# Condition row loaded first, last quotient in halves, and a last attention group whose norm sums, mixes and outputs are interleaved

## The chip, the core and the metric

The kernel runs on one core of a Trainium2 chip. Its time is the device time of one execution in microseconds (us); lower is better. Engines are named as in the profile: PE (TensorE, matrix multiply), DVE (VectorE), ACT (ScalarE), POOL (GpSimd), SP (SyncE, here only issuing transfers). Each engine works through its own instructions in order and waits on counters (semaphores) that other engines raise.

## The reference

Two layers, each an attention part and a mixture-of-experts part (MoE), each part fed through a "condition" gate. `x` is 4 x 256 x 256 (sequences, positions, channels).

```python
x = x + attn0(cond(x, f, f, w, u, cond_512), ...)    # gated delta rule, 16 key heads, 32 value heads of 128
x = x + ffn0(cond2(x, f, f, ...), ...)               # MoE, 64 experts
x = x + attn1(cond3(...), ...)                       # mixer
x = x + ffn1(cond4(...), ...)                        # MoE, 8 experts

# cond: bidirectional decaying sums along the positions
tf = sigmoid(sum(time_emb, -1))                      # time_emb is cond_512, one row for each sequence
decay = exp(-exp(w)) * (0.5 + 0.5 * tf)
a, b = a * decay + ek_t * v_t, b * decay + ek_t      # forward and reverse, ek = exp(min(k, 30))
out = sigmoid(r) * num / max(den, 1e-8) * (0.8 + 0.2 * tf)

# end of attn0, core being the delta rule's result for each value head
out = core * rsqrt(mean(core * core, -1) + EPS) * norm_w
out = out * silu(z)
return out.reshape(B, S, VAL_DIM) @ w_out
```

## The kernel before

All 1024 positions (4 sequences) stand along the free axis, channels on the 128 partitions in two tiles (c = 0, 1). 512 positions are a "half". The program has four phases; the change touches the first (`front_part` and `delta_phase`) and, through its end, the border to the MoE phase.

**Front part** (`front_part`). It computes `cond` into `rT`, the input of all projections. `least(c)` caps `f` on DVE (L209), `least_own(c)` caps `f + u` (L212); ACT makes exponentials of both: `into_bank(c)` (L151, into PSUM), `into_own(c)` (L154, L156). The row `cond` is summed on DVE (L245, `tsum`), ACT takes its exponential `es`, and four tiny DVE instructions (L250 to L253) turn it into the decay factors `fac`, which the scans (L217) need. `tout` (L258) is another tiny one. A scan over one tile is four DVE instructions, one for each sequence, from PSUM. POOL forms the numerators' and denominators' own terms meanwhile: three 128x1024 `tensor_tensor` for each c (L135, L137, L138) as soon as ACT has both exponentials, then L142. `quotient(c)` (L236 to L238) writes `rT`; the projections on PE wait for it by `r_ready`, ACT evicts the first of them (L820), and DVE convolves (L1082).

**Attention** (`delta_phase`). Eight groups g of four value heads. A group ends in eight units n (value head v = n // 2, half h = n % 2). For a unit PE runs `mix` (L626, L628), ACT squares it, POOL adds `qsq` (`add`, L1325, raises `sum_ready`), PE sums over the partitions with a matmul of ones (`rms`, the "norm sum", L541), ACT takes logarithm and exponential (`root`, L886 and L888), DVE scales (`normalize`, L1119, raises `og_ready`), and the product with the SiLU gate `zs` follows ("gating"; POOL's `multiply`, L1330, raises `gated`). `output` (L549) multiplies the gated values by `wo`; an output tile u = 2c + h takes the four heads of one half, so that a group has 16 output matmuls on PE. For groups 0 to 6 these run inside the next group, beside its Gram matrices; DVE adds them to `xT` (`add_output`, L1100). For the last group they stand behind everything else on PE, tile by tile, and the sums go to the border.

The order of every engine is written out by hand. In the last group PE's order before is: mix n, then norm sum n-2; from n = 4 on a mix waits for normalization n-4, which frees its PSUM bank (four banks in rotation, two for norm sums). ACT's order is: square n, root n-2. POOL's is: add n, multiply n-2. DVE inverts triangular blocks before that (`outer` and subtractions, L1209 to L1230), which PE waits for, and two `add_output` of the group before stand inside and behind it.

**Border.** For each quarter of `xT` DVE adds the last output sums (`add_quarter`, L1427), ACT takes a sigmoid (L1408) and DVE multiplies by the gate (L1418). PE's first MoE matmuls (L1801) wait for the two quarters of the first half.

Of the kernel before, what the change touches and what calls it, by code (L numbers as in the profile page):

```python
# [7 lines left out]
ALU = mybir.AluOpType  # L8
# [54 lines left out]
def front_part(a, env, keep, room):  # L63
# [43 lines left out]
    def sync(sp):  # L107
        sp.dma_start(f[:, 0, :], a["fT"][0:P, :]).then_inc(f_in[0], 16)
# [35 lines left out]
    def scalar(act):  # L144
        act.dma_start(wu[:], a["wu"]).then_inc(wu_in, 16)
        act.dma_start(cond, a["cond"].partition_broadcast(P)).then_inc(cond_in, 16)
# [58 lines left out]
    def vector(dve):  # L205
# [27 lines left out]

        def quotient(c):
# [4 lines left out]

        dve.wait_ge(f_in[0], 16)  # L240
# [16 lines left out]
        scan(0, df, ek, 1).then_inc(fwd_ready, 1)  # L257
        dve.tensor_scalar(tout[:], tf, -0.2, -0.8, ALU.mult, ALU.add).then_inc(tout_ready, 1)  # L258
# [15 lines left out]
        quotient(1)  # L274
# [58 lines left out]
def delta_phase(nc, ctx, a, env, keep):  # L333
# [105 lines left out]

    def m_diag(v, k):  # L440
        return by_tile[:, v * B + k // 2, k % 2, 2 * P:3 * P]
# [7 lines left out]
    def sync(sp):  # L449
# [20 lines left out]
        def group(g, first, last):  # L470
# [17 lines left out]
            sp.wait_ge(tr_ready, g * TURNS + 2)  # L488
            sp.dma_start(wo[:], a["wo"][ds(g, 1), :, :, :].rearrange("o p v n -> (o p) v n")).then_inc(wo_in, 16)
# [18 lines left out]
    def tensor(pe):  # L508
# [29 lines left out]
        def rms(g, n):  # L538

            pe.wait_ge(sum_ready, g * NU + n + 1)  # L540
            pe.matmul(banks[6 + n % 2][:], ones[:], sq[:, n % 3, :], start=True, stop=True).then_inc(rms_full, 1)  # L541
# [79 lines left out]
        def mix(g, n):  # L621
            v, h = n // NH, n % NH
            b = banks[2 + n % 4]
# [6 lines left out]
            last.then_inc(mix_full, 1)  # L630

        def group(g, first, last_group):
# [122 lines left out]

            for n in range(NU):
# [5 lines left out]
                if n >= 2:  # L762
                    if n >= 4:
                        pe.wait_ge(ln_done, g * NU + n - 3)
                    elif not last_group:
                        pe.wait_ge(lk_done, p * GK + n - 1)
                    else:
                        pe.wait_ge(out_added, g * 4 + n - 3)
                    rms(g, n - 2)
                if not last_group and n >= 1:  # L770
# [6 lines left out]
            if not last_group:  # L777
                project_v(p, NU - 1)
# [9 lines left out]
        pe.wait_ge(front["r_ready"], 2)  # L788
        for n in range(2):
            half(0, n, 1)  # L790
# [14 lines left out]
        for u in (0, 2, 1, 3):  # L805
            if u < 2:
                pe.wait_ge(og_ready, NG * NU - 1 + u)
            else:
                pe.wait_ge(ln_done, NG * NU - 3 + u)
            for v in range(GV):  # L810
# [1347 lines left out]
```

## Time and profile before

| | |
|---|---|
| median of 3 runs | 1457.3 us (1453.5 to 1460.29) |
| profiled execution, its own time | 1452.27 us |
| its span, first to last instruction | 1450.5 us |
| PE busy | 1365.4 us, 94% of the span |
| DVE busy | 1079.7 us, 74% |
| ACT busy | 853.9 us, 59% |
| POOL busy | 462.1 us, 32% |
| mean granted PE clock | 0.990 of full |

The span is measured from the first to the last instruction; the execution's own time has 1.8 us more around it. A busy PE is not a PE at its peak, since the ends of matmuls are modelled. One fp32 matmul of the program often has two records in the trace, so that "x2" beside a norm sum is one norm sum. SPq and ACTq in a row are the parts of SP and ACT that issue transfers.

### The profile page before, as it was taken

The numbers are of one execution on the slowest core, as the hardware profiler recorded it, in microseconds if no ns is written. First come the engines' busy times: TensorE is split into PE (matmuls) and PEld (weight loads), VectorE is DVE, ScalarE is ACT, GpSimd is POOL, SyncE is SP. The second block draws the span as 40 slices with busy tenths as digits, with TensorE's granted clock in tenths as the row PEclk, the third lists the DMA queues.
The fourth block names the chain that finished last, engine by engine and source line by source line (L and its number), as shares of the span: only waits on it lengthen the run. The fifth ranks groups of instructions, "written<-read, shape, count | busy, mean of one in ns | idle before, by whom it ended". The sixth has DMA issues, their size and how long they took to land.

```text
span 1450.5 us, 22073 instructions
## 1 busy us (share of the span) xinstructions
PE 1365.4 (94%) x7888; PEld 767.7 (53%) x7888; DVE 1079.7 (74%) x2468; ACT 853.9 (59%) x1745; POOL 462.1 (32%) x375
## 2 busy tenths in 40 slices
PE   0879999999999999999999999988999999999998
PEld 0534754754664574575475476475444444444443
DVE  8898899889789889989988988955599675613000
ACT  4577677678578667767767857755533333212432
POOL 5151161161153135116116115215064343200432
PEclk9999999999999999999999999979999999999999
DMA  3120030030021022003003002102283444100220
GB/s 108 43 94 16 16 124 9 8 116 22 17 76 62 17 66 73 16 16 123 16 2 124 15 17 77 33 17 94 69 232 101 117 128 117 59 0 0 78 97 29
DMA packets 39092, 88.70 MB, mean 61 GB/s; under 512 B 5384, under 2 KB 25352, under 8 KB 37840
## 3 DMA queue, kind: packets, MB, share of 16 engines
q1 hardware_dynamic: 38704, 87.23, 19.5%
q8 instruction: 62, 1.02, 0.3%
q14 instruction: 38, 0.31, 0.1%
q10 hardware_dynamic: 288, 0.14, 0.0%
HBM read 84.77 MB, written 2.59 MB: 60 GB/s over the span
## 4 chain that ended last, share of the span: by engine, by line
PE 68%; DVE 18%; ACT 8%; issue 3%; DMA 2%; POOL 1%; DVEq 0%; ACTq 0%; SPq 0%; POOLq 0%
PE bank L512 13%; PE bank L1812 12%; PE bank L1790 11%; PE bank L1911 5%; DVE m L1179 5%; PE bank L611 4%; PE bank L626 4%; DVE m L1183 3%; PE bank L574 3%; PE bank L541 3%; DVE conv L1082 3%; PE bank L606 2%; PE bank L617 2%; PE bank L628 2%; ACT conv L834 2%
## 5 line engine op out<-in xcount | busy, mean ns | idle before, releaser
L1082 DVE SCALAR_TENSOR_TENSOR conv<-bank,taps,conv 128x510 f32<-128x510 f32 x366 | 270.4, 743 | 27.7 <-ACT conv L820 18.4
L512 PE MATMUL bank<-rT,wf 128*128 128x512 f32 x512 | 253.8, 611 | 6.9 <-DVE conv L1093 4.1
L1662 POOL TENSOR_TENSOR ffn_weighted<-ffn_relu,ffn_wide 128x512 f32<-128x512 f32 x96 | 128.7, 1374 | 299.9 <-DMA ffn_wide<-ffn_shares 148.0
L1812 PE MATMUL bank<-ffn_weighted,feat 128*128 128x512 f32 x400 | 186.8, 595 | 3.8 <-POOL ffn_weighted L1662 3.8
L1790 PE MATMUL bank<-rT,feat 128*128 128x512 f32 x400 | 187.4, 595 | 0.0
L1325 POOL TENSOR_TENSOR sq<-sq,qsq 128x512 f32<-128x512 f32 x64 | 82.9, 1296 | 270.3 <-ACT sq L1008 269.6
L1673 ACT ACTIVATE ffn_relu<-bank 128x512 f32<-128x512 f32 x100 | 59.6, 596 | 182.3 <-PE bank L1790 182.3
L512 PEld LDWEIGHTS bank<-rT,wf 128*128 128x128 f32 x512 | 89.5, 191 | 87.9 <-issue 73.7
L1812 PEld LDWEIGHTS bank<-ffn_weighted,feat 128*128 128x128 f32 x400 | 76.0, 190 | 100.1 <-issue 98.2
L1790 PEld LDWEIGHTS bank<-rT,feat 128*128 128x128 f32 x400 | 76.0, 191 | 93.9 <-issue 93.1
L574 PE MATMUL bank<-rT,wz 128*128 128x512 f32 x256 | 115.3, 604 | 8.9 <-DVE m L1183 6.1
L549 PE MATMUL bank<-zs,wo 128*128 128x512 f32 x256 | 119.9, 595 | 3.0 <-DVE m L1183 3.0
L820 ACT ACTIVATE conv<-bank,taps 128x512 f32<-128x512 f32 x122 | 84.1, 712 | 47.2 <-PE bank L512 46.7
L1427 DVE TENSOR_TENSOR xT<-xT,bank 128x512 f32<-128x512 f32 x16 | 10.6, 685 | 130.4 <-PE bank L1812 112.7
L1330 POOL TENSOR_TENSOR zs<-zs,rs 128x512 f32<-128x512 f32 x64 | 81.7, 1277 | 62.4 <-DVE rs L1119 61.7
L1372 POOL COPY t<-tmp 32x1024 f32<-32x1024 f32 x16 | 16.5, 1030 | 265.3 <-DVE tmp L1239 264.8
L1209 DVE TENSOR_TENSOR tmp<-mt,rs 128x126 f32<-128x126 f32 (+35 forms) x488 | 99.3, 243 | 1.2 <-DVE mt L1200 0.5
L1343 POOL TENSOR_TENSOR z<-z,mask 128x512 f32<-128x512 f32 x64 | 81.1, 1277 | 43.0 <-DMA z<-decay_rows 41.3
L1179 DVE SCALAR_TENSOR_TENSOR m<-bank,ccol,z 128x512 f32<-128x512 f32 x128 | 94.6, 739 | 0.2
L574 PEld LDWEIGHTS bank<-rT,wz 128*128 128x128 f32 x256 | 48.7, 193 | 74.0 <-issue 62.7
L626 PE MATMUL bank<-m,z 128*128 128x256 f32 x256 | 77.8, 386 | 2.6 <-DVE rs L1119 2.5
L865 ACT ACTIVATE z<-z,gcol 128x256 f32<-128x256 f32 x128 | 63.4, 495 | 23.4 <-POOL z L1343 23.2
(235 smaller groups left out, 2612.0 us busy)
## 6 DMA issues: line engine op xcount, KB each, us to landing
z<-decay_rows SPq DMA_DIRECT2D x64, 384.0 KB, 4.0
ffn_wide<-ffn_shares SPq DMA_DIRECT2D x64, 256.0 KB, 5.3
feat<-in_L_chunks_dram SPq DMA_DIRECT2D x25, 512.0 KB, 4.2
wf<-in_wf_dram SPq DMA_DIRECT2D x8, 1024.0 KB, 4.9
wz<-in_wz_dram SPq DMA_DIRECT2D x8, 512.0 KB, 3.6
wo<-in_wo_dram SPq DMA_DIRECT2D x8, 512.0 KB, 3.8
ffn_wide<-ffn_shares SPq DMA_DIRECT2D x8, 512.0 KB, 4.0
m<-in_fT_dram SPq DMA_DIRECT2D x2, 512.0 KB, 5.1
```

Source lines behind the costliest of these rows:

```text
L512: ins = pe.matmul(banks[bank_of(p, n)][:], wf[:, c, ORDER[n // NH], :], rT[:, c, halves(n % NH)], start=(c == 0), stop=(c == CT - 1))
L549: ins = pe.matmul(banks[b][:], wo[:, v, c * P:(c + 1) * P], zs[:, v, halves(h)], start=(v == 0), stop=(v == GV - 1))
L574: last = pe.matmul(banks[n % 4][:], wz[:, c, v, :], rT[:, c, halves(h)], start=(c == 0), stop=(c == CT - 1))
L626: pe.matmul(b[:, i * T:(i + 1) * T], z[:, v, 2 * s, :], m[:, v * B + s, 0:T], start=True, stop=False, skip_group_check=True)
L820: act.activation(conv[:, n % HF, :], banks[bank_of(p, n)][:], ACT.Copy, scale=taps[:, ORDER[n // NH], KS - 1:KS]).then_inc(conv0_ready, 1)
L1082: dve.scalar_tensor_tensor(acc[:, :, k:], src[:, :, 0:T - k], taps[:, ORDER[n // NH], KS - 1 - k:KS - k], acc[:, :, k:], ALU.mult, ALU.add ...
L1179: dve.scalar_tensor_tensor(to[:, 0:2 * T].rearrange("p (a i) -> p a i", a=2), banks[b0][:].rearrange("p (a i) -> p a i", a=2), ccol[:, v, ...
L1209: return t, dve.tensor_tensor(t, mt[:, j, rows].unsqueeze(2).to_broadcast([P, n, j + 1]), inv[:, j, 0:j + 1].unsqueeze(1).to_broadcast([P, ...
L1325: pool.tensor_tensor(out, out, qsq[:, n // 4, halves(n % NH)], ALU.add).then_inc(sum_ready, 1)
L1662: pool.tensor_tensor(hw[:, j, u, :], h2[:, j, u, :], wide[:, j, u // NH % BLOCKS, halves(u % NH)], ALU.mult).then_inc(weighted, 1)
L1790: last = pe.matmul(banks[u][:], chunk[:, slot, c, t * P:(t + 1) * P], rT[:, c, halves(h)], start=(c == 0), stop=(c == CT - 1))
L1812: last = pe.matmul(banks[4 + 2 * c + h][:], chunk[:, slot, CT + t, c * P:(c + 1) * P], of, start=start, stop=stop, skip_group_check=True)
```

## The change

1. **Front.** The transfer of the row `cond` moves from ACT's queue, behind `wu`, to the front of SP's queue. DVE sums it before anything else; ACT takes `es` before `into_bank(0)`. `least(1)` and `least_own(1)` move from before the decay factors to behind the first scan.
2. **Quotient in halves.** For c = 1 the three quotient instructions run on one half after the other; PE's second projection half for n = 0 waits for the first half of `rT` alone, for n = 1 for the second.
3. **Last group on PE** (`last_mixes`). Three PSUM banks for mixes (0 to 2), one for norm sums (3), four for output tiles (4 to 7). The order is: norm sum n-3, a wait for normalization n-3, mix n, output matmuls of unit n-4; then the last three norm sums with outputs between them.
4. **Last group, other engines.** The gating runs on DVE (`gated_last`, behind each normalization) and not on POOL; the table for logarithm and exponential is loaded before the triangular stage and not behind the second square; the two `add_output` of tiles 2 and 3 move from the triangular inversion to behind `merged64`; SP's load of `wo` waits for the group before by `out_full`, since those adds no longer stand ahead of it.

```diff
     def sync(sp):
+        sp.dma_start(cond, a["cond"].partition_broadcast(P)).then_inc(cond_in, 16)
         sp.dma_start(f[:, 0, :], a["fT"][0:P, :]).then_inc(f_in[0], 16)
...
     def scalar(act):
         act.dma_start(wu[:], a["wu"]).then_inc(wu_in, 16)
-        act.dma_start(cond, a["cond"].partition_broadcast(P)).then_inc(cond_in, 16)
...
-        into_bank(0)
         act.wait_ge(tsum_ready, 1)
         act.activation(es, tsum, ACT.Exp, scale=-1.0).then_inc(decay_exps, 1)
+        into_bank(0)
...
+        def quotient_by_halves(c):
+            dve.wait_ge(rec_ready, 2 * c + 2)
+            step.need(step.n)
+            for h in range(NH):
+                x, y = df[:, c, halves(h)], db[:, c, halves(h)]
+                step(dve.tensor_tensor(x, x, y, ALU.mult))
+                step(dve.scalar_tensor_tensor(x, x, 2.0, y, ALU.subtract, ALU.mult))
+                dve.tensor_tensor(rT[:, c, halves(h)], nf[:, c, halves(h)], x, ALU.mult).then_inc(r_ready, 1)
...
+        dve.wait_ge(cond_in, 16)
+        dve.reduce_sum(tsum, cond, AX_X).then_inc(tsum_ready, 1)
         dve.wait_ge(f_in[0], 16)
         least(0)
         dve.wait_ge(wu_in, 16)
         least_own(0)
-        dve.wait_ge(cond_in, 16)
-        dve.reduce_sum(tsum, cond, AX_X).then_inc(tsum_ready, 1)
-        dve.wait_ge(f_in[1], 16)
-        least(1)
-        least_own(1)
...
         scan(0, df, ek, 1).then_inc(fwd_ready, 1)
+        dve.wait_ge(f_in[1], 16)
+        least(1)
+        least_own(1)
         dve.tensor_scalar(tout[:], tf, -0.2, -0.8, ALU.mult, ALU.add).then_inc(tout_ready, 1)
...
-        quotient(1)
+        quotient_by_halves(1)
...
+    def mix_bank(g, n):
+        return banks[n % 3 if g == NG - 1 else 2 + n % 4]
+
+    def rms_bank(g, n):
+        return banks[3 if g == NG - 1 else 6 + n % 2]
...
             sp.wait_ge(tr_ready, g * TURNS + 2)
+            if last:
+                sp.wait_ge(out_full, g * 4)
...
+        def last_mixes(g):
+
+            def outputs(n):
+                for c in range(CT):
+                    u = c * NH + n % NH
+                    output(g, u, 4 + u, n // NH)
+
+            for n in range(NU):
+                if n < 4:
+                    pe.wait_ge(evicted, g * EVICTS + 16 + n + 1)
+                if n >= 3:
+                    pe.wait_ge(ln_done, g * NU + n - 3)
+                    rms(g, n - 3)
+                    pe.wait_ge(og_ready, g * NU + n - 2)
+                mix(g, n)
+                if n == 4:
+                    pe.wait_ge(out_added, g * 4)
+                if n >= 4:
+                    outputs(n - 4)
+            for n in range(NU - 3, NU):
+                pe.wait_ge(ln_done, g * NU + n)
+                rms(g, n)
+                outputs(n - 1)
+            outputs(NU - 1)
...
-        pe.wait_ge(front["r_ready"], 2)
-        for n in range(2):
+        for n in range(NH):
+            pe.wait_ge(front["r_ready"], 2 + n)
             half(0, n, 1)
...
-        for u in (0, 2, 1, 3):
-            if u < 2:
-                pe.wait_ge(og_ready, NG * NU - 1 + u)
-            else:
-                pe.wait_ge(ln_done, NG * NU - 3 + u)
-            for v in range(GV):
-                output(NG - 1, u, 4 + u, v)
...
+            if last_group:
+                act.preload_act_table_set("natural_log_exp_and_others")
...
+        def gated_last(g, n):
+
+            out = zs[:, n // NH, halves(n % NH)]
+            dve.wait_ge(og_ready, g * NU + n + 1)
+            dve.tensor_tensor(out, out, rs[:, n % 3, :], ALU.mult).then_inc(gated, 1)
...
-                if j == 16 and not first:
+                if j == 16 and not first and not last_group:
                     add_output(g - 1, 2, 6)
...
+            if last_group:
+                add_output(g - 1, 2, 6)
+                add_output(g - 1, 3, 7)
...
                     normalize(g, n - 1)
+                    if last_group:
+                        gated_last(g, n - 1)
...
-                if n >= 2:
+                if n >= 2 and g < NG - 1:
                     multiply(g, n - 2)
```

PE, last group, before: one unit from the middle (mixes are L626 and L628, norm sums L541, the counters waited for in brackets) and the end of the group with its first output tile (L549).

```order
L541 MATMUL bank<-sq,ones 128x512 [waits sum_ready,out_added]
L626 MATMUL bank<-m,z 128x256 [waits og_ready]
L628 MATMUL bank<-m,z 128x128
L626 MATMUL bank<-m,z 128x256
L628 MATMUL bank<-m,z 128x128
...
L541 MATMUL bank<-sq,ones 128x512 [waits sum_ready,ln_done] x3
L549 MATMUL bank<-zs,wo 128x512 [waits gated,wo_in,og_ready]
L549 MATMUL bank<-zs,wo 128x512 [waits gated] x3
```

PE, last group, in the changed kernel: a unit from the middle and the end of the group (mixes are now L643 and L645, norm sums L558, outputs L566).

```order
L558 MATMUL bank<-sq,ones 128x512 [waits sum_ready,ln_done]
L643 MATMUL bank<-m,z 128x256 [waits og_ready]
L645 MATMUL bank<-m,z 128x128
L643 MATMUL bank<-m,z 128x256
L645 MATMUL bank<-m,z 128x128
L566 MATMUL bank<-zs,wo 128x512 [waits gated] x2
...
L558 MATMUL bank<-sq,ones 128x512 [waits sum_ready,ln_done]
L566 MATMUL bank<-zs,wo 128x512 [waits gated] x2
L558 MATMUL bank<-sq,ones 128x512 [waits sum_ready,ln_done]
L566 MATMUL bank<-zs,wo 128x512 [waits gated] x4
```

In both the norm sum right ahead of mix n is that of unit n-3. The mix waited for normalization n-4, whose norm sum stood one mix further up; now it waits for normalization n-3, whose norm sum is the one right ahead. Two output matmuls follow each mix from n = 4 on, and four stand at the end where there were sixteen.

DVE, start of the program, before (L209 and L212 are the caps, L245 the row's sum, L217 the scans).

```order
L209 TENSOR_SCALAR m<-m 128x1024
L212 TENSOR_SCALAR m<-m,wu 128x1024
L245 TENSOR_REDUCE front_small<-mt 128x4
L209 TENSOR_SCALAR m<-m 128x1024
L212 TENSOR_SCALAR m<-m,wu 128x1024
L250 TENSOR_SCALAR front_small<-front_small 128x4
...
L253 TENSOR_TENSOR fac<-front_small 128x16
L217 SCALAR_TENSOR_TENSOR z<-fac,bank 128x256 x4
L258 TENSOR_SCALAR tout<-front_small 128x4
L217 SCALAR_TENSOR_TENSOR zs<-fac,bank 128x256 x4
```

The same place in the changed kernel (L250 is now the row's sum, L267 `tout`).

```order
L250 TENSOR_REDUCE front_small<-mt 128x4
L209 TENSOR_SCALAR m<-m 128x1024
L212 TENSOR_SCALAR m<-m,wu 128x1024
L256 TENSOR_SCALAR front_small<-front_small 128x4
...
L259 TENSOR_TENSOR fac<-front_small 128x16
L217 SCALAR_TENSOR_TENSOR z<-fac,bank 128x256 x4
L209 TENSOR_SCALAR m<-m 128x1024
L212 TENSOR_SCALAR m<-m,wu 128x1024
L267 TENSOR_SCALAR tout<-front_small 128x4
L217 SCALAR_TENSOR_TENSOR zs<-fac,bank 128x256 x4
```

The row's sum moved to the front, and the second pair of caps moved behind the first scan, so that with `tout` three short instructions stand together there.

## Rows read from the trace of the kernel before

**Rows 1.** Chain of waits, end of the first layer's attention: start us, us, work.

```profile
992.99 1.27 POOL zs L1330
994.26 1.23 POOL sq L1325
...
1004.11 13.82 PE bank L549 x32
...
1018.19 1.97 PE bank L1801 x16
```

**Rows 2.** PE timeline there: start us, us, line, op, out<-in, xcount [idle before].

```profile
980.93 0.60 PE L626 MATMUL bank<-m,z 128*128 128x256 f32 x2
...
984.86 1.02 PE L541 MATMUL bank<-sq,ones 128*128 128x512 f32 x2
...
992.97 0.70 PE L626 MATMUL bank<-m,z 128*128 128x256 f32 x2 [1.37 <-DVE rs L1119]
...
994.38 1.02 PE L541 MATMUL bank<-sq,ones 128*128 128x512 f32 x2
995.24 0.59 PE L626 MATMUL bank<-m,z 128*128 128x256 f32 x2
...
997.69 0.70 PE L626 MATMUL bank<-m,z 128*128 128x256 f32 x2
```

**Rows 3.** ACT timeline there, one root (logarithm, exponential).

```profile
995.50 0.69 ACT L886 ACTIVATE rs<-bank,cols 128x512 f32<-128x512 f32 x1 [0.32 <-PE bank L541]
996.22 0.63 ACT L888 ACTIVATE rs<-rs 128x512 f32<-128x512 f32 x1
```

**Rows 4.** DVE timeline: an output add, a normalization, border multiplies.

```profile
941.55 0.67 DVE L1100 TENSOR_TENSOR xT<-xT,bank 128x512 f32<-128x512 f32 x1
...
996.88 0.75 DVE L1119 SCALAR_TENSOR_TENSOR rs<-bank,norm_w,rs 128x512 f32<-128x512 f32 x1 [3.06 <-ACT rs L888]
...
1011.71 1.48 DVE L1418 TENSOR_TENSOR rT<-conv 128x512 f32<-128x512 f32 x2
```

**Rows 5.** DVE and POOL timelines, first group: a capped copy beside POOL.

```profile
85.94 1.37 DVE L1134 TENSOR_SCALAR slice<-slice,wu 128x256 f32<-128x256 f32 x1
...
85.90 1.26 POOL L1336 TENSOR_TENSOR conv<-conv,zs 128x506 f32<-128x506 f32 x1 [1.05 <-DVE conv L1093]
```

**Rows 6.** DVE and POOL timelines, MoE stage: scans beside multiplies.

```profile
1060.21 1.68 DVE L1509 TENSOR_TENSOR_SCAN late_fwd_den<-late_now,late_exps 128x256 f32<-128x256 f32 x1
...
1050.95 12.01 POOL L1662 TENSOR_TENSOR ffn_weighted<-ffn_relu,ffn_wide 128x512 f32<-128x512 f32 x8 [43.26 <-DMA ffn_wide<-ffn_shares]
```

**Rows 7.** Timeline, start of the program, all engines.

```profile
0.74 0.39 SPq L108 DMA_DIRECT2D m<-in_fT_dram  x1
...
4.57 0.69 DVE L209 TENSOR_SCALAR m<-m 128x1024 f32<-128x1024 f32 x1 [4.57 <-DMA m<-in_fT_dram]
...
5.30 1.03 ACT L151 ACTIVATE bank<-m 128x1024 f32<-128x1024 f32 x1
...
9.36 0.16 DVE L250 TENSOR_SCALAR front_small<-front_small 128x4 f32<-128x4 f32 x1
...
10.19 2.42 DVE L217 TENSOR_TENSOR_SCAN z<-fac,bank 128x256 f32<-128x256 f32 x4
...
10.40 2.35 POOL L135 TENSOR_TENSOR m<-m 128x1024 f32<-128x1024 f32 x1 [7.63 <-ACT m L156]
...
12.69 2.41 DVE L217 TENSOR_TENSOR_SCAN zs<-fac,bank 128x256 f32<-128x256 f32 x4
```

**Rows 8.** Timeline, end of the front part.

```profile
46.28 1.23 DVE L238 TENSOR_TENSOR rT<-z 128x1024 f32<-128x1024 f32 x1
...
49.61 4.52 DVE L1082 SCALAR_TENSOR_TENSOR conv<-bank,taps,conv 128x510 f32<-128x510 f32 x6 [2.01 <-ACT conv L820]
```

**Rows 9.** Clock in the MoE stage: one of --windows, and the PE timeline.

```profile
1053.20:1056.60 3.40, 3.40 (x5) 1.33 (x4) 3.33 (x3) 0.00 (x0) 3.40 (x4) 0.50 1.05 237
...
1052.36 2.90 PE L1812 MATMUL bank<-ffn_weighted,feat 128*128 128x512 f32 x4 [1.94 <-POOL ffn_weighted L1662]
```

More of the change, by code:

```diff
@@ L540, in rms @@
             pe.wait_ge(sum_ready, g * NU + n + 1)
-            pe.matmul(banks[6 + n % 2][:], ones[:], sq[:, n % 3, :], start=True, stop=True).then_inc(rms_full, 1)
+            pe.matmul(rms_bank(g, n)[:], ones[:], sq[:, n % 3, :], start=True, stop=True).then_inc(rms_full, 1)
         def output(g, u, b, v):
@@ L622, in mix @@
             v, h = n // NH, n % NH
-            b = banks[2 + n % 4]
+            b = mix_bank(g, n)
             for i in range(2):
@@ L753, in group @@
                 solve(v, 1)
+            if last_group:
+                last_mixes(g)
+                return
             for n in range(NU):
@@ L764, in group @@
                         pe.wait_ge(ln_done, g * NU + n - 3)
-                    elif not last_group:
+                    else:
                         pe.wait_ge(lk_done, p * GK + n - 1)
-                    else:
-                        pe.wait_ge(out_added, g * 4 + n - 3)
                     rms(g, n - 2)
-                if not last_group and n >= 1:
+                if n >= 1:
                     project_v(p, n - 1)
@@ L776, in group @@
             rms(g, NU - 2)
-            if not last_group:
-                project_v(p, NU - 1)
+            project_v(p, NU - 1)
             pe.wait_ge(ln_done, g * NU + NU - 2)
@@ L804, in tensor @@
         groups(pe, group)
-        for u in (0, 2, 1, 3):
-            if u < 2:
-                pe.wait_ge(og_ready, NG * NU - 1 + u)
-            else:
-                pe.wait_ge(ln_done, NG * NU - 3 + u)
-            for v in range(GV):
-                output(NG - 1, u, 4 + u, v)
     def scalar(act):
@@ L885, in root @@
             act.wait_ge(rms_full, g * NU + n + 1)
-            act.activation(rs[:, n % 3, :], banks[6 + n % 2][:], ACT.Ln, scale=1.0 / HD, bias=EPSQ).then_inc(ln_done, 1)
+            act.activation(rs[:, n % 3, :], rms_bank(g, n)[:], ACT.Ln, scale=1.0 / HD, bias=EPSQ).then_inc(ln_done, 1)
             act.wait_ge(ln_done, g * NU + n + 1)
@@ L1007, in group @@
                 act.wait_ge(mix_full, g * NU + n + 1)
-                act.activation(sq[:, n % 3, :], banks[2 + n % 4][:], ACT.Square).then_inc(sq_ready, 1)
+                act.activation(sq[:, n % 3, :], mix_bank(g, n)[:], ACT.Square).then_inc(sq_ready, 1)
                 if n >= 2:
@@ L1014, in group @@
                     take_silu(6 + n)
-                if n == 1:
+                if n == 1 and not last_group:
                     act.preload_act_table_set("natural_log_exp_and_others")
@@ L1118, in normalize @@
             r = rs[:, n % 3, :]
-            dve.scalar_tensor_tensor(r, banks[2 + n % 4][:], norm_w[:, 0:1], r, ALU.mult, ALU.mult).then_inc(og_ready, 1)
+            dve.scalar_tensor_tensor(r, mix_bank(g, n)[:], norm_w[:, 0:1], r, ALU.mult, ALU.mult).then_inc(og_ready, 1)
+        def gated_last(g, n):
+            out = zs[:, n // NH, halves(n % NH)]
+            dve.wait_ge(og_ready, g * NU + n + 1)
+            dve.tensor_tensor(out, out, rs[:, n % 3, :], ALU.mult).then_inc(gated, 1)
         def slice_part(k, u):
@@ L1239, in group @@
             dve.transpose(invU.rearrange("p n c -> p c n"), inv.rearrange("p i c -> p c i")).then_inc(tr_ready, 1)
-            if not first:
+            if not first and not last_group:
                 add_output(g - 1, 3, 7)
@@ L1288, in group @@
                     normalize(g, n - 1)
+                    if last_group:
+                        gated_last(g, n - 1)
                 fill(HF + n)
@@ L1309, in vector @@
         normalize(NG - 1, 7)
+        gated_last(NG - 1, 7)
     def last_sum(dve, k):
@@ L1384, in group @@
                     hide(g + 1, n + AHEAD - NU)
-            for n in (NU - 2, NU - 1):
-                multiply(g, n)
+            if g < NG - 1:
+                for n in (NU - 2, NU - 1):
+                    multiply(g, n)
         for g in range(NG):
```

## The prediction

> **What bounds the kernel now.** I read the page's chain of waits first, then the timelines of the three stretches that the change touches, and windows for the clock.
>
> The last attention group, from its first mix at 980.93 [rows 2] to the first MoE matmul at 1018.19 [rows 1], takes 37.26 us. In the chain two things fill it. From 992.99 on POOL's gating and adding take turns, 1.27 and 1.23 us each [rows 1], and PE waits for them: the reader sees a mix that sat idle 1.37 us [rows 2]. Then come sixteen output matmuls in 13.82 us [rows 1], 0.86 apiece. PE's own work in the stage is 8 mixes of 1.31 (three take 980.93 to 984.86 [rows 2]), 8 norm sums of 0.86 (994.38 to 995.24 [rows 2]) and 16 outputs of 0.86: 31.1 us. So some 6 us of the stage are waits, and no reordering there can give back more.
>
> The front part is bound by DVE: the first scan starts at 10.19, the next at 12.69 [rows 7], and from there DVE has hardly a gap until `rT` is written at 47.51 (46.28 plus 1.23) and the first convolution starts at 49.61 [rows 8]. Whatever delays a scan there delays everything behind it.
>
> **The last group.** What counts is how long a mix waits. Before, from norm sum 3 (994.38) to mix 7, which waits for normalization 3 (997.69), it was 3.31 us [rows 2]: 1.12 until the logarithm at 995.50, 0.72 to the exponential, 0.66 to the normalization at 996.88 and 0.81 to the mix [rows 2 to 4]. Between the two PE did norm sum 4 and mix 6, so it stood little. In the changed order nothing lies between norm sum n-3 and mix n but a wait for exactly this chain. PE starts instructions in order: at 992.97 a mix waited 1.37 us while the norm sum behind it stood too [rows 2]. So each of mixes 3 to 7 costs PE 3.31 from the norm sum's start, of which 0.86 is work and 2.45 a wait. The outputs, which could fill it, stand behind the mix.
>
> Step by step from the first mix: norm sum 0 starts at 3.93. Unit 3 takes 3.31 plus a mix started cold of 1.41 (992.97 to 994.38 [rows 2]), 4.72. Units 4 to 7 add two outputs of 0.86: 6.44 each, 25.8 together; norm sum 5 starts at 34.4. Norm sum 6 follows 0.86 plus 1.73 later, at 37.0. A gated value is ready 4.0 after its norm sum starts: the 2.50 to the normalization, its 0.75 [rows 4], and a product of 0.74 (two border products take 1.48 [rows 4]). So the outputs of unit 5 wait until 38.4 and norm sum 7 starts at 40.1; unit 6's end by 42.8; unit 7's start at 44.1 and end at 45.9. The border now hangs on DVE, which does the last product first: from 44.1 two adds of 0.67 (the output add [rows 4]), a sigmoid taken like the exponential's 0.63 [rows 3] and a product of 0.74 give 46.8. Against 37.26: **+9.6**.
>
> Inside this: the gating on DVE is hidden, since DVE is free while PE mixes, and POOL's remaining adds are not due then; without that cover each costs up to 1.3. The table load was on ACT's path before the first logarithm; it moves under the inversion, where ACT waits, and its gain is inside the numbers above (norm sum 0 is taken to be answered at once). SP's wait on `out_full` is met long before: nothing.
>
> The two output adds that leave the inversion: the one in its middle stood on DVE's own chain, 0.67 with some overlap [rows 4]: **-0.6** at the start of the stage. The other stood between two transposes, behind the first of which PE was already at work: nothing, at most another -0.6. Behind `merged64` DVE has nothing else to do.
>
> **The front.** f lands later. The lower bound is one issue, 0.39; the f transfer took 3.8 from 0.74 to 4.57 [rows 7] for four times the bytes of `cond`, so a quarter, 1.0, is the upper one. I take 0.7: f at 5.3. From there: a cap of 0.69 and another, then 0.83 of tiny ones (9.36 to 10.19), and the scan starts 2.2 later, at 7.5 instead of 10.19. That is the gain. The scan takes 2.42, and at 9.8 the second caps are issued, 4.5 after f. Now POOL: ACT starts 0.73 after the cap and has three exponentials of 1.03 (5.30 [rows 7]), so POOL's first 2.35 us instruction (10.40 [rows 7]) starts at 9.1, ahead of the cap, and two more are queued.
>
> The row for that meeting: a capped copy of 128x256 issued 0.04 after POOL started took 1.37 and ended with POOL's instruction at 87.16 plus 0.15 [rows 5]. Of a queue of POOL instructions the scans beside eight multiplies show that the two engines take turns: 1.68 for a scan and 12.01 us for eight multiplies, 1.50 apiece [rows 6]. So the first cap waits until 11.5, the second until POOL's second instruction ends (2.35 plus 0.45), the tiny `tout` until the third: the next scan starts at about 17.1 instead of 12.69, **+4.4**. Were nothing held, it would start at 11.4, -1.3; were only the first cap held, 13.0, +0.3. I take turns, since rows 6 show it for instructions that queue on both sides. The Trainium skill ("SBUF — State Buffer", section "Who interferes with whom") says that VectorE and GpSimd share a port pair that whoever starts first holds for its whole instruction while the other fully blocks. By that rule all three are held, as in the first of these sums, and the trace agrees where it shows the case, with the 1.37 us of the copy.
>
> The halves: three products of 0.74 instead of 1.23 each give PE its first half after 2.2 instead of 3.7; both halves together take 4.4. The convolution started 2.1 after `rT` was whole; now PE and ACT are done by then, and it starts 0.2 behind, at 4.6 instead of 5.8: **-1.2**; between 0 and -1.5. The front gives **+3.2** (-1.0 if only the first cap is held, -2.5 if none).
>
> **The clock.** At 1052.36 PE started after a wait of 1.94 us, four records took 2.90, and the clock was granted at 0.50, the 1.2 GHz level, from 1053.2 to 1056.6 [rows 9]; after the 1.37 at 992.97 it was not lowered, the mix there took 1.41 [rows 2]. The stage now has five waits of 2.45. A fall costs up to half of 3.4 us if PE is always busy, 1.7; PE is busy 4.0 of 6.44 here, so 1.05 is the other end. I take two falls at 1.3, **+2.6**; the bounds are none and five at 1.7, 8.5.
>
> **Sum.** 9.6 - 0.6 + 3.2 + 2.6 = 14.8 on the profiled execution's 1452.27 gives 1467.1. That execution lies 5.0 below the median of the three runs; on the median, 1457.3, it gives **1472**.
>
> **Rivals.**
> - *Only the first cap is held, or none.* For it: DVE's two caps need no wait between them. Against it: rows 6. 4 to 6 us less: 1466 to 1468, and with no fall of the clock 1464 to 1465. Chance 0.2.
> - *The clock falls at every wait.* For it: rows 9, with a shorter wait. Against it: after a fall PE is busier. 1457.3 + 9.6 - 0.6 + 3.2 + 8.5 = 1478. Chance 0.1. The Trainium skill ("TensorE: Matmul & The Clock Gate", section "A second HAM failure mode: psum-queue depth-cycling") tells of a kernel whose short idles between groups of matmuls make the clock go back and forth. By that rule it is this rival; one row of this case shows a fall after a short wait.
> - *PE does not stand behind the waiting mix* (the other side): the outputs of unit n-4 or other matmuls run during the wait. Place: the 2.45 between norm sum and mix. Then the stage is its work, 31.1, plus the end (2.0) and the border (0.9), 34.0: -3.3, and with -0.6 and the front's -2.5 to +3.2 the time is 1451 to 1457. It turns where the wait left on each mix is below some 0.5 us: 9.6 over five mixes is 1.9 less than the 2.45. Against it: rows 2, where PE stood. Chance 0.1.
>
> **How the numbers follow.** 0.5% of 1457.3 is 7.3 us, about what a measurement of this kernel can tell from no change. The forecast, 0.55, spans none to three falls, 1469 to 1474. Everything that could gain, the stage, the inversion and the front at their best, is 6.4 us (3.3, 0.6 and 2.5), under that bound; faster has 0.04, left for what I have not seen. Same is the third rival and the low end of the first, 0.10 and 0.06: 0.16. Slower: 0.80. The range, 1459 to 1481, reaches from the first rival at its best, with the second add's 0.6, no fall and on the lowest run (1453.5 + 9.6 - 1.2 - 2.5), to the second rival with the highest run's 3 us; it leaves out the third rival and a little on either side, under 2 in 10.
>
> **What would show it.** In the profile after: norm sum to mix 3.3 us, mix to mix 6.4, in the last group; 47 us from its first mix to the first MoE matmul; PE's clock there below 1.00 in one or more stretches; POOL's three instructions of 2.35 us at about 9 to 17 us with two caps and `tout` ending just behind one each; the second scan at 17; the first convolution 4.6 after the last quotient begins. I am wrong if mixes follow norm sums in under 2 us, or if the caps take 0.7.

## The result, and the profile after

The changed kernel takes 1473.0 us (median of 8 runs, 1470.6 to 1479.2), against 1458.4 for the kernel before in the same comparison (8 runs): ratio 1.0118, 95% interval 1.0095 to 1.0141. It is slower by 14.6 us by the medians, 17.2 by the ratio; the forecast was 1472. The profiled execution took 1477.06, 4.0 over the median, with a span of 1475.3 us.

The last attention group, on PE's timeline (start us, us, line, op, out<-in, xcount [idle before <- releaser]), answers to [rows 1, 2]:

```profile
984.85 0.60 PE L643 MATMUL bank<-m,z 128*128 128x256 f32 x2
...
988.78 1.02 PE L558 MATMUL bank<-sq,ones 128*128 128x512 f32 x2
992.16 1.14 PE L643 MATMUL bank<-m,z 128*128 128x256 f32 x2 [2.36 <-DVE rs L1155]
...
994.81 1.47 PE L558 MATMUL bank<-sq,ones 128*128 128x512 f32 x2
998.56 0.73 PE L643 MATMUL bank<-m,z 128*128 128x256 f32 x2 [2.29 <-DVE rs L1155]
...
1003.37 1.02 PE L558 MATMUL bank<-sq,ones 128*128 128x512 f32 x2
1006.68 0.70 PE L643 MATMUL bank<-m,z 128*128 128x256 f32 x2 [2.29 <-DVE rs L1155]
...
1009.81 1.02 PE L558 MATMUL bank<-sq,ones 128*128 128x512 f32 x2
1013.12 0.70 PE L643 MATMUL bank<-m,z 128*128 128x256 f32 x2 [2.29 <-DVE rs L1155]
...
1016.25 1.02 PE L558 MATMUL bank<-sq,ones 128*128 128x512 f32 x2
1019.56 1.22 PE L643 MATMUL bank<-m,z 128*128 128x256 f32 x2 [2.29 <-DVE rs L1155]
...
1024.36 1.02 PE L558 MATMUL bank<-sq,ones 128*128 128x512 f32 x2
...
1037.23 1.97 PE L1850 MATMUL bank<-wz,rT 128*128 128x64 f32 x16 [1.00 <-DVE rT L1467]
```

Read the norm sums (L558) and the mixes behind them (L643, those with a wait): 1003.37 to 1006.68, 1009.81 to 1013.12 and 1016.25 to 1019.56 are 3.31 us each, and norm sum to norm sum there is 6.44. All five waits are 2.29 to 2.36. From first mix to first MoE matmul the stage takes 52.4 us; before it was 37.26 [rows 1, 2].

Three of the mixes ran at a low clock. Windows of 10 us (busy us and instructions of each engine, then the granted clock, DMA share and GB/s) show where:

```profile
990.00:1000.00 10.00, 5.55 (x16) 3.92 (x17) 4.21 (x8) 3.14 (x5) 2.46 (x2) 0.78 0.21 57
1000.00:1010.00 10.00, 7.71 (x23) 4.22 (x22) 1.44 (x2) 2.52 (x4) 2.30 (x2) 0.87 0.69 283
1010.00:1020.00 10.00, 5.42 (x17) 2.71 (x17) 2.65 (x4) 3.24 (x5) 1.49 (x2) 0.98 0.00 0
1020.00:1030.00 10.00, 9.56 (x24) 5.03 (x24) 2.24 (x4) 3.24 (x5) 1.26 (x1) 0.85 0.00 0
```

The number behind the five busy times is the granted clock as a share of 2.4 GHz: behind the waits of mixes 3, 4 and 7 it was lowered, behind those of 5 and 6 it was not. The unit behind norm sum 0 takes 6.03 (988.78 to 994.81) where 4.72 was worked out, the next 8.56 where 6.44 was, and the one behind norm sum 4 takes 8.11 (1016.25 to 1024.36): 1.31, 2.12 and 1.67 over, 5.1 together. The first of these falls reaches into the second unit, whose norm sum still takes 1.47 instead of 1.02.

The front, on DVE's and then POOL's timeline, answers to [rows 7]:

```profile
5.97 0.42 DVE L250 TENSOR_REDUCE front_small<-mt 128x4 f32<-128x256 f32 x1 [5.97 <-DMA mt<-in_cond_dram]
7.48 0.69 DVE L209 TENSOR_SCALAR m<-m 128x1024 f32<-128x1024 f32 x1 [1.09 <-DMA m<-in_fT_dram]
...
9.57 2.42 DVE L217 TENSOR_TENSOR_SCAN z<-fac,bank 128x256 f32<-128x256 f32 x4
11.91 2.22 DVE L209 TENSOR_SCALAR m<-m 128x1024 f32<-128x1024 f32 x1
14.05 2.83 DVE L212 TENSOR_SCALAR m<-m,wu 128x1024 f32<-128x1024 f32 x1
16.80 2.30 DVE L267 TENSOR_SCALAR tout<-front_small 128x4 f32<-128x4 f32 x1
19.02 2.41 DVE L217 TENSOR_TENSOR_SCAN zs<-fac,bank 128x256 f32<-128x256 f32 x4
```

```profile
11.24 2.34 POOL L136 TENSOR_TENSOR m<-m 128x1024 f32<-128x1024 f32 x1 [8.47 <-ACT m L156]
13.65 2.67 POOL L138 TENSOR_TENSOR z<-z,m 128x1024 f32<-128x1024 f32 x1
16.29 2.79 POOL L139 TENSOR_TENSOR m<-m 128x1024 f32<-128x1024 f32 x1
```

Lay the two over each other: a cap that takes 0.69 at 7.48 takes 2.22 at 11.91 and ends just behind POOL's first instruction (13.58), the next ends behind the second (16.32), and `tout`, four numbers a row, ends behind the third (19.08). By the Trainium skill ("SBUF — State Buffer", section "Who interferes with whom"), where VectorE and GpSimd contend for the pair of ports that they share, the engine that starts first holds the pair for its whole instruction; these rows agree.

The end of the front, DVE and ACT, answers to [rows 8]:

```profile
50.30 0.69 DVE L239 TENSOR_TENSOR z<-z,zs 128x512 f32<-128x512 f32 x1
...
54.42 0.17 DVE L1107 COPY taps<-taps_all 128x32 f32<-128x32 f32 x1
55.48 1.53 DVE L1118 SCALAR_TENSOR_TENSOR conv<-bank,taps,conv 128x510 f32<-128x510 f32 x2 [0.89 <-ACT conv L854]
```

```profile
54.67 0.69 ACT L854 ACTIVATE conv<-bank,taps 128x512 f32<-128x512 f32 x1 [4.69 <-DVE taps L1107]
```

The first convolution starts at 55.48, 5.87 later than before, and ACT ahead of it has waited 4.69 us, in the end for a copy of 0.17 on DVE.

### The profile page after: what moved, and what is told of

Its sections match the earlier page's. It is cut to its first block, busy times and chain, and to the rows that moved or that the text cites. A ratio compares the mean times of both kernels' runs of the same rounds, so it can differ in the third digit from the quotient of the medians.

```text
span 1475.3 us, 22079 instructions
## 1 busy us (share of the span) xinstructions
PE 1377.1 (93%) x7888; PEld 773.8 (52%) x7888; DVE 1091.9 (74%) x2479; ACT 855.9 (58%) x1745; POOL 453.5 (31%) x367
## 3 DMA queue, kind: packets, MB, share of 16 engines
q8 instruction: 62, 1.02, 0.3%
## 4 chain that ended last, share of the span: by engine, by line
PE 69%; DVE 17%; ACT 9%; issue 3%; DMA 2%; POOL 0%; SPq 0%; DVEq 0%; ACTq 0%; POOLq 0%
PE bank L529 13%; PE bank L1861 12%; PE bank L1839 11%; PE bank L1960 5%; DVE m L1221 4%; PE bank L643 4%; PE bank L628 4%; PE bank L591 3%; DVE m L1225 3%; PE bank L558 3%; DVE conv L1118 3%; PE bank L623 2%; ACT conv L868 2%; ACT z L930 2%; PE bank L645 2%
## 5 line engine op out<-in xcount | busy, mean ns | idle before, releaser
L1839 PE MATMUL bank<-rT,feat 128*128 128x512 f32 x400 | 191.2, 605 | 0.0
L566 PE MATMUL bank<-zs,wo 128*128 128x512 f32 x256 | 122.4, 600 | 4.7 <-DVE m L1225 3.0
L1251 DVE TENSOR_TENSOR tmp<-mt,rs 128x126 f32<-128x126 f32 (+35 forms) x488 | 102.5, 256 | 0.8
L643 PE MATMUL bank<-m,z 128*128 128x256 f32 x256 | 80.4, 397 | 11.5 <-DVE rs L1155 11.5
L1378 POOL TENSOR_TENSOR zs<-zs,rs 128x512 f32<-128x512 f32 x56 | 71.3, 1274 | 59.6 <-DVE rs L1155 59.5
L1155 DVE SCALAR_TENSOR_TENSOR rs<-bank,norm_w,rs 128x512 f32<-128x512 f32 x64 | 48.0, 749 | 50.7 <-ACT rs L922 50.0
```

The source lines that it names most:

```text
L566: ins = pe.matmul(banks[b][:], wo[:, v, c * P:(c + 1) * P], zs[:, v, halves(h)], start=(v == 0), stop=(v == GV - 1))
L643: pe.matmul(b[:, i * T:(i + 1) * T], z[:, v, 2 * s, :], m[:, v * B + s, 0:T], start=True, stop=False, skip_group_check=True)
L1251: return t, dve.tensor_tensor(t, mt[:, j, rows].unsqueeze(2).to_broadcast([P, n, j + 1]), inv[:, j, 0:j + 1].unsqueeze(1).to_broadcast([P, ...
L1839: last = pe.matmul(banks[u][:], chunk[:, slot, c, t * P:(t + 1) * P], rT[:, c, halves(h)], start=(c == 0), stop=(c == CT - 1))
```

## The experiments

"Stage" is from the first mix of the last group to the first MoE matmul, in the profiled execution of each; ratios are to the kernel before, run beside each, and are the safer measure, since the median of the kernel before was 1455.1 to 1458.4 from one set of runs to another. The first mix comes behind 900 us of other work: in e7, whose program up to there is that of before, it came 1.3 us earlier.

| kernel | first convolution | first mix | stage | median us | ratio, 95% interval |
|---|---|---|---|---|---|
| before | 49.61 | 980.93 | 37.26 | | 1 |
| changed | 55.48 | 984.85 | 52.38 | 1473.0 | 1.0118 (1.0095 to 1.0141) |
| e1 last group only | 49.50 | 990.51 | 52.21 | 1468.0 | 1.0082 (1.0063 to 1.0101) |
| e2 front only | 56.05 | 985.52 | 37.26 | 1462.9 | 1.0032 (1.0011 to 1.0053) |
| e3 halves only | 49.13 | 979.11 | 37.27 | 1455.6 | 1.0002 (0.9985 to 1.0020) |
| e4 outputs in the wait | 55.17 | 985.37 | 42.15 | 1461.7 | 1.0050 (1.0032 to 1.0068) |
| e5 caps back | 49.99 | 979.16 | 52.28 | 1465.3 | 1.0072 (1.0045 to 1.0099) |
| e6 cond on ACT's queue | 56.06 | 985.40 | 52.19 | 1473.4 | 1.0115 (1.0074 to 1.0156) |
| e7 gating on VectorE only | 49.56 | 979.61 | 39.25 | 1455.1 | 1.0000 (0.9977 to 1.0023) |
| e8 gating, halves, taps, adds | 48.84 | 980.39 | 36.95 | 1455.1 | 0.9993 (0.9968 to 1.0018) |
| e9 waits 3 and 4 kept busy | 55.62 | 985.41 | 47.35 | 1470.2 | 1.0090 (1.0069 to 1.0111) |
| e10 norm sum a unit earlier | 48.24 | 979.46 | 33.86 | 1449.3 | 0.9949 (0.9931 to 0.9967) |

**The parts alone.** e1 is the changed kernel with the front of before:

```diff
...
-        dve.wait_ge(cond_in, 16)
-        dve.reduce_sum(tsum, cond, AX_X).then_inc(tsum_ready, 1)
         dve.wait_ge(f_in[0], 16)
         least(0)
         dve.wait_ge(wu_in, 16)
         least_own(0)
+        dve.wait_ge(cond_in, 16)
+        dve.reduce_sum(tsum, cond, AX_X).then_inc(tsum_ready, 1)
+        dve.wait_ge(f_in[1], 16)
+        least(1)
+        least_own(1)
...
-        quotient_by_halves(1)
+        quotient(1)
...
```

> The last group as in the changed kernel (mix order, banks, products on VectorE, adds behind merged64, table load early), the front as before. Theory (the waits between norm sum and mix make the loss): first mix about 0.6 us earlier than before, 980.4; from the first mix to the first MoE matmul 47.3 us plus what the clock's falls add (none to three at 1.3 to 2.1), 47 to 53; the time 9 to 14 us over before. Rival (the front carries a good half of the 14.6 us): stage as in the changed kernel, but the time no more than 7 us over before, because later stages take it back.

Stage 52.21, time +11.9 (0.0082 of 1456; interval 9.2 to 14.7): the theory. Its profiled execution was late by 9.6 us at the first mix already, with the clock at 0.96 from 110 to 300 us, where its program is that of before; so that first mix says nothing of the edit.

e2 is the kernel before with the front's new order:

```diff
+        sp.dma_start(cond, a["cond"].partition_broadcast(P)).then_inc(cond_in, 16)
         sp.dma_start(f[:, 0, :], a["fT"][0:P, :]).then_inc(f_in[0], 16)
...
         scan(0, df, ek, 1).then_inc(fwd_ready, 1)
+        dve.wait_ge(f_in[1], 16)
+        least(1)
+        least_own(1)
...
```

> Only the front's order: the row cond first on SP's queue, its sum first on VectorE, the second caps and tout behind the first scan. Theory (VectorE and GpSimd take turns): f lands near 7.5, first scan near 9.6, second near 19.0 (before 12.69), first convolution about 6.5 us later than before (before 49.61), the time 4 to 6 us over before. Rival (the delay is absorbed further on): first convolution 6.5 later but the time within 2 us of before.

Second scan at 19.12, first convolution 6.44 late, first mix 4.59 late; by the ratio +4.7, in the theory's range, though the interval (1.6 to 7.7) just reaches the rival's 2. The stage is 37.26, exactly that of before.

e3 is the kernel before with the last quotient in halves:

```diff
-        quotient(1)
+        quotient_by_halves(1)
...
-        pe.wait_ge(front["r_ready"], 2)
-        for n in range(2):
+        for n in range(NH):
+            pe.wait_ge(front["r_ready"], 2 + n)
             half(0, n, 1)
```

> Only the last quotient in halves, with PE's wait for each half. Theory (as forecast): the first convolution 1.2 us earlier, near 48.4, time -1.2. Rival (ScalarE's first tap waits for the copy of the taps, which VectorE does behind both halves): -0.5 to -0.7, near 49.0, and ScalarE's first tap there ends its wait on that copy; time within 1 us of before.

The rival: 49.13, 0.48 earlier, no measurable gain in time. ACT's row there reads like that of the changed kernel:

```profile
48.33 0.69 ACT L829 ACTIVATE conv<-bank,taps 128x512 f32<-128x512 f32 x1 [4.69 <-DVE taps L1080]
```

The three parts sum to 11.9 + 4.7 + 0.3 = 16.9 by their ratios; the whole is 17.2 by its own (0.0118 of 1458). With intervals of about 3 us to either side of each, nothing speaks against their adding.

**The wait on PE.** e4 lets the outputs fill it:

```diff
                     rms(g, n - 3)
-                    pe.wait_ge(og_ready, g * NU + n - 2)
-                mix(g, n)
                 if n == 4:
                     pe.wait_ge(out_added, g * 4)
                 if n >= 4:
                     outputs(n - 4)
+                if n >= 3:
+                    pe.wait_ge(og_ready, g * NU + n - 2)
+                mix(g, n)
```

> The changed kernel with the two outputs of unit n-4 moved from behind mix n to between norm sum n-3 and the wait of mix n. Theory (the loss is PE standing through the chain from norm sum to normalization): the wait of mixes 4 to 7 shrinks from 2.45 to 0.73, the unit from 6.44 to 4.6, the stage to 40 to 42, and the clock falls once (behind mix 3, whose wait stays 2.45) instead of three times; time 7 to 12 us below the changed kernel, 1461 to 1466. Rival (the engines behind the mixes, VectorE and ScalarE, set the unit's length, not the wait): unit stays over 6, time 1471 to 1475.

PE's timeline in e4:

```profile
1005.21 1.02 PE L558 MATMUL bank<-sq,ones 128*128 128x512 f32 x2
1006.07 1.88 PE L566 MATMUL bank<-zs,wo 128*128 128x512 f32 x4
1008.52 0.70 PE L643 MATMUL bank<-m,z 128*128 128x256 f32 x2 [0.57 <-DVE rs L1156]
...
1009.93 1.02 PE L558 MATMUL bank<-sq,ones 128*128 128x512 f32 x2
```

Norm sum to mix is still 3.31; but 1.72 of it is now output matmuls, the wait is 0.57, and the unit 4.72. The stage falls by 10.2 us to 42.15: four units shorter by 1.72 are 6.9, and the clock is lowered only behind mix 3, two falls fewer, which leaves 3.3 for them. The time falls by 11.3 by the medians (9.9 by the ratios). The same instructions on the same engines, in another order: the rival is refuted.

**The turns in the front.** e5 puts the two caps back; e6 puts the transfer back.

```diff
         least_own(0)
+        dve.wait_ge(f_in[1], 16)
+        least(1)
+        least_own(1)
...
         scan(0, df, ek, 1).then_inc(fwd_ready, 1)
-        dve.wait_ge(f_in[1], 16)
-        least(1)
-        least_own(1)
```

> The changed kernel with the two caps of the second half back ahead of the decay factors; the row cond stays first. Theory (the caps and tout meet GpSimd's three queued instructions and the engines take turns): the caps take 0.7 each, the first scan starts near 11, the second near 13.5 instead of 19.02, the first convolution near 50 instead of 55.48; time 4 to 5.5 us below the changed kernel, 1468 to 1469. Rival (the front is late because of the transfers, not of the turns): second scan still after 16, time 1471 to 1473.

```diff
-        sp.dma_start(cond, a["cond"].partition_broadcast(P)).then_inc(cond_in, 16)
...
         act.dma_start(wu[:], a["wu"]).then_inc(wu_in, 16)
+        act.dma_start(cond, a["cond"].partition_broadcast(P)).then_inc(cond_in, 16)
```

> The changed kernel with the transfer of cond back on ScalarE's queue behind wu; all else as changed. Theory (f lands 2.9 late because cond's broadcast is ahead of it in SP's queue): f lands near 4.6 instead of 7.48, the first scan near 8, the second near 16.5 to 17, since the turns stay; time 1.5 to 2.5 us below the changed kernel, 1470.5 to 1471.5. Rival (f is late for another reason, as the transfers all share the same engines): f stays after 6.5, time within 1 us of the changed kernel.

DVE in e5:

```profile
8.78 0.69 DVE L209 TENSOR_SCALAR m<-m 128x1024 f32<-128x1024 f32 x1
...
13.21 0.41 DVE L267 TENSOR_SCALAR tout<-front_small 128x4 f32<-128x4 f32 x1
13.53 2.41 DVE L217 TENSOR_TENSOR_SCAN zs<-fac,bank 128x256 f32<-128x256 f32 x4
```

The caps cost 0.69 again, `tout` 0.41, and the second scan starts 5.49 us earlier than in the changed kernel: the theory. The time falls by 7.8 us by the medians (6.7 by the ratios), more than the 4 to 5.5 expected, but not clear of it by the intervals. In e6 the turns stay, and the rows of the transfers (out<-in, queue, op, xcount, KB each, median us from issue to landing) are first one of the changed kernel, then two of e6:

```profile
m<-in_fT_dram SPq DMA_DIRECT2D x2, 512.0 KB, 6.7
```

```profile
m<-in_fT_dram SPq DMA_DIRECT2D x2, 512.0 KB, 5.1
...
mt<-in_cond_dram ACTq DMA_DIRECT2D x1, 128.0 KB, 6.5
```

f is back at its old 5.1 us, so `cond` ahead of it is what delayed it. But there is no gain: now `cond` is late, and since its sum stands first on DVE everything waits for it. DVE in e6:

```profile
7.74 0.42 DVE L250 TENSOR_REDUCE front_small<-mt 128x4 f32<-128x256 f32 x1 [7.74 <-DMA mt<-in_cond_dram]
...
10.16 2.42 DVE L217 TENSOR_TENSOR_SCAN z<-fac,bank 128x256 f32<-128x256 f32 x4
```

Both expectations of e6 missed: the theory had the cause but not the first scan, which came at 10.16 and not at 8, nor the time; the rival had the time (1.0115 against 1.0118) but not f.

**Gating on VectorE, order of before.** e7 moves the product alone:

```diff
                     normalize(g, n - 1)
+                    if last_group:
+                        gated_last(g, n - 1)
...
-                if n >= 2:
+                if n >= 2 and g < NG - 1:
                     multiply(g, n - 2)
...
```

> The kernel before, with one thing of the change alone: in the last group VectorE does the gating product right behind each normalization, and GpSimd only adds; the order of the matmuls is that of before. Theory (before, the stage waits for GpSimd's 1.27 and 1.23 us a unit, and the norm sum comes with a whole mix between it and the mix that needs it): first mix to first MoE matmul 31.5 to 33.5 instead of 37.26, time 4 to 6 us below before, 1450 to 1452. Rival (the norm's chain holds PE in this order too, so that the change's order cost nothing by itself): stage over 36, time within 1 us of before.

My theory fell: the stage is 39.25, and the rival's numbers came. DVE in e7:

```profile
987.03 0.75 DVE L1119 SCALAR_TENSOR_TENSOR rs<-bank,norm_w,rs 128x512 f32<-128x512 f32 x1 [2.20 <-ACT rs L888]
987.81 1.49 DVE L1125 TENSOR_TENSOR zs<-zs,rs 128x512 f32<-128x512 f32 x1
...
991.59 0.74 DVE L1119 SCALAR_TENSOR_TENSOR rs<-bank,norm_w,rs 128x512 f32<-128x512 f32 x1
```

DVE, and then PE, in the kernel before:

```profile
989.47 1.38 DVE L1159 SCALAR_TENSOR_TENSOR mt<-mt,slice 128x256 f32<-128x256 f32 x1
990.88 1.37 DVE L1161 SCALAR_TENSOR_TENSOR slice<-mt,tout 128x256 f32<-128x256 f32 x1
992.17 0.74 DVE L1119 SCALAR_TENSOR_TENSOR rs<-bank,norm_w,rs 128x512 f32<-128x512 f32 x1
```

```profile
1003.01 1.10 PE L541 MATMUL bank<-sq,ones 128*128 128x512 f32 x2 [1.37 <-POOL sq L1325]
```

Already before, mix 5 waited its 1.37 [rows 2] for normalization 1 at 992.17, which stood on DVE behind three instructions of another part of the program (on the tile `slice`), two of them drawn out to 1.38 and 1.37 beside POOL. That wait ended before the turns on POOL that the prediction put it down to began, at 992.99 [rows 1]; what waited for POOL was a norm sum further on, at 1003.01, by chance also 1.37. In e7 the product (1.49, beside an add on POOL) stands ahead of the same three instructions; mix 5 waits 2.11, and the clock is lowered behind it (granted clock 0.83 from 990 to 1000). So taking POOL's turns away did not shorten the stage: DVE's queue took their place. e8 adds to e7 the halves, the copy of the taps ahead of them (`between` waits for the small loads and calls `take_taps(0)`), and the two output adds and the table load at their places in the changed kernel.

```diff
         numerator(1)
+        between()
         quotient_by_halves(1)
...
```

> The kernel before with the last quotient in halves and the taps copied ahead of it, gating on VectorE in the last group, the two output adds behind merged64 and the table load early there; front and order of matmuls as before. Theory: first convolution near 48.4 (before 49.61), first mix 1.5 to 2 us earlier, stage 31 to 33; the parts add, time 6 to 8 us below before, 1448 to 1450. Rival (the taps' copy is not what held ScalarE): convolution at 49.1 as with the halves alone, and the time that of gating alone within 1 us.

The theory missed: the stage is 36.95 and not 31 to 33, and the time is that of before (interval 4.7 us below to 2.6 above) and not 6 to 8 below. The clock is not lowered, though mix 5 waits 2.11 as in e7. The convolution starts at 48.84, 0.29 earlier than with the halves alone, not at 48.4; ACT's first tap there, at 48.04, waited in the end for PE and no longer for the copy. It is no better kernel.

**The clock.** e9 keeps PE busy in two of the five waits:

```diff
                     rms(g, n - 3)
+                    if n == 3:
+                        pe.wait_ge(out_added, g * 4)
+                    if n < 5:
+                        for _ in range(2):
+                            pe.matmul(banks[4][:], ones[:], sq[:, (n - 3) % 3, :], start=True, stop=True)
                     pe.wait_ge(og_ready, g * NU + n - 2)
                 mix(g, n)
-                if n == 4:
-                    pe.wait_ge(out_added, g * 4)
```

> The changed kernel with two extra matmuls of 128x512, whose result is overwritten, in the waits of mixes 3 and 4 (1.72 of the 2.45 us); waits 5 to 7 stay. Theory (the clock falls because PE stands idle there): no fall after mixes 3 and 4, still one after mix 7; unit 3 takes 4.7 and unit 4 6.4 instead of 6.03 and 8.56; stage 48.5 to 49.5 instead of 52.4, time 3 to 3.5 us below the changed kernel, 1469.5 to 1470. Rival (the falls have another cause and come back elsewhere in the stage): three falls still, stage 51 to 53, time 1472 to 1474.

PE in e9, the first two waits and the last:

```profile
992.72 0.70 PE L643 MATMUL bank<-m,z 128*128 128x256 f32 x2 [0.64 <-DVE rs L1158]
...
997.44 0.70 PE L643 MATMUL bank<-m,z 128*128 128x256 f32 x2 [0.57 <-DVE rs L1158]
...
1016.76 0.70 PE L643 MATMUL bank<-m,z 128*128 128x256 f32 x2 [2.29 <-DVE rs L1158]
```

No mix is long any more, the last one neither, and the clock is 1.00 in each 10 us from 980 to 1040. The stage is 47.35: the three falls cost the changed kernel 52.38 - 47.35 = 5.0 us, 1.7 each, as the 5.1 read from its units says too. The time falls by 2.9 by the medians and 4.1 by the ratios, with intervals that overlap, so the price rests on the stage. That mix 7 runs at full speed after the same wait of 2.29 was not expected.

**The order that the idea wanted.** e10 has the front of before with halves and early taps, and the last group of the changed kernel with norm sum n-2, not n-3, ahead of mix n, the outputs of n-4 between them, and ACT's logarithm of a unit one step earlier:

```diff
+                if n == 3:
+                    pe.wait_ge(ln_done, g * NU)
+                    rms(g, 0)
                 if n >= 3:
-                    pe.wait_ge(ln_done, g * NU + n - 3)
-                    rms(g, n - 3)
-                    pe.wait_ge(og_ready, g * NU + n - 2)
-                mix(g, n)
+                    pe.wait_ge(ln_done, g * NU + n - 2)
+                    rms(g, n - 2)
                 if n == 4:
                     pe.wait_ge(out_added, g * 4)
                 if n >= 4:
                     outputs(n - 4)
...
+                if n >= 3:
+                    pe.wait_ge(og_ready, g * NU + n - 2)
+                mix(g, n)
...
```

> Front as before, with the quotient in halves and the taps copied ahead of it; in the last group the order of the changed kernel with each norm sum one unit earlier (two mixes old instead of three) and the outputs of unit n-4 ahead of the wait of mix n. Theory (order alone decides: with two other pieces of work between a norm sum and the mix that needs it PE hardly waits): only mix 3 waits over 2, units of 3.9 to 4.3 behind it, stage 34.5 to 36 (before 37.26, changed 52.4), first convolution near 48.8, time 2 to 4 us below before, 1452 to 1454. Rival (VectorE becomes the bound, with its slice parts ahead of normalization 1 and two instructions a unit): mix 4 waits over 3, stage 37 to 39, time within 1.5 us of before.

PE in e10:

```profile
990.76 0.59 PE L644 MATMUL bank<-m,z 128*128 128x256 f32 x2
...
992.07 1.02 PE L559 MATMUL bank<-sq,ones 128*128 128x512 f32 x2
992.93 1.88 PE L567 MATMUL bank<-zs,wo 128*128 128x512 f32 x4
994.64 0.59 PE L644 MATMUL bank<-m,z 128*128 128x256 f32 x2
...
1013.32 1.97 PE L1861 MATMUL bank<-wz,rT 128*128 128x64 f32 x16 [0.85 <-DVE rT L1478]
```

From mix 4 on there is no wait at all; a unit is its work, 3.88 us (990.76 to 994.64), and the stage 33.86. The ratio to before is 0.9949 (0.9931 to 0.9967), 7.4 us: the one version that beats both, and by more than the 2 to 4 expected. Mix 3 did not wait over 2 either (0.39, behind 0.84 at its norm sum). Its stage is 18.5 us shorter than the changed kernel's and 3.4 shorter than that of before, and its first convolution starts 1.37 earlier. These two make 4.8, the low end of the interval (4.8 to 10.1); where the rest comes from, if it is one, is not shown.

## Why the prediction was right

**The last group** (+9.6 forecast without the clock) was right in its mechanism and nearly in its size: 3.31 from norm sum to mix and 6.44 a unit came as worked out, the stage without falls is 47.35 (e9) where 46.8 was forecast, +10.1. e4 and e10 show that it was PE's standing behind the chain: with other work put into the wait the loss shrinks, and with the norm sum a unit earlier as well it is gone.

**The output add** out of the inversion (-0.6) was right: from the transpose ahead of the inversion to the one behind it DVE takes 22.41 (933.94 to 956.35), before 22.96 (928.92 to 951.88), -0.55.

**The clock** was the mis-sized term there: two falls at 1.3 were taken, 2.6; it was three at 1.7, 5.0 (e9), inside the bounds of 0 to 8.5. The upper end of the price of one fall, 1.7, held. The Trainium skill ("TensorE: Matmul & The Clock Gate", section "A second HAM failure mode: psum-queue depth-cycling") has the clock of one kernel go back and forth over short idles between groups of matmuls; the changed kernel's rows agree, with three falls behind five waits. e9's three waits of 2.29 at 1.00 show that such an idle alone does not lower it. The rival of a fall at every wait is refuted.

**The front** (+3.2) was under-forecast. That the engines take turns was right: 9.45 us from the first scan to the second (9.57 to 19.02), 9.6 forecast; the rival that only the first cap is held is refuted by the rows and by e5. The mis-sized term is f: 0.7 late was taken, from bounds of 0.39 to 1.0; it was 2.9 (7.48 instead of 4.57). The step that failed was to scale f's time by the bytes of `cond`: 128 KB first in the queue delayed f by more than its share, and the first scan came at 9.57, not 7.5. The halves brought 0.66 and not 1.2 at the convolution (50.30 to 55.48, against 5.84 from the last quotient to 49.61 before), because "PE and ACT are done by then" left out that ACT's first tap waits for the copy of the taps, which stands on DVE behind both halves (e3); with the copy ahead of them the convolution starts 0.77 (e8) and 1.37 (e10) earlier than before. Of the 5.87 at the convolution 3.92 were left at the first mix in the profiled execution, and e2's ratio says 4.7 in the time (1.6 to 7.7).

**The stage of before** was misread in one place: the 1.37 of mix 5 was DVE's, not POOL's (e7). The sum does not use it.

**The sum** came within 1 us of the time, 14.8 against 14.6 by the medians and 17.2 by the ratio. Put in what the runs showed for each term: 10.1, -0.6, 5.0 for the front (4.7 and 0.3, e2 and e3) and 5.0 for the clock make 19.5. So the terms were short by 4.7 together, most of it the front and the clock, and some 2 to 5 us of what the terms show did not appear in the time; the interval of the ratio (13.9 to 20.6) covers them, and no run shows where they went. That the sum came so close is luck in part.

**The other side.** The third rival, outputs running in the wait, priced at 34.0 for the stage, did not happen in the changed kernel. e10 made it happen: 33.86.

## What to carry to other kernels

Count, for each instruction on an in-order engine, what stands between the work that starts a chain and the instruction that waits for its end: here the outputs were moved forward in time, but behind the wait instead of into it, and the same instructions cost 18.5 us more in one order than in another (5.0 of it the clock). A small instruction costs what stands in front of it, not what it does: four numbers a row took 2.30 us beside a busy neighbour, and a copy of 0.17 cost the halves part of their gain. When a part is taken off a crowded engine, read what the receiving engine has queued there first (e7).

## What the runs showed of the hardware

A 128 KB transfer of one row to all partitions, first in SP's queue, brought f's first 512 KB in at 7.48 instead of 4.57 us, though its issue takes 0.4; put on the other queue, f's transfers took 5.1 us again and `cond` 6.5.

In all four kernels with the changed order and unfilled waits (changed, e1, e5, e6) the stage is 52.2 to 52.4, but three like waits at the end of e9's stage brought no fall. The third fall came behind mix 7 in three of the four and behind mix 6 in e5 (its first matmul there 1.22 instead of 0.70); a wait of 2.11 brought a fall in e7 and none in e8. What decides whether the clock falls behind a wait of 2.3 us stays open.
